# One part for layers 0 and 1, another for layer 2: a six-part graph pipeline with orders by phase

## What was changed

Part f is divided: g holds the first norm, L1 and the second norm; f holds L2 and the third norm. In iteration t part a now works on graph t+3, g on t+2, f on t+1, the others as before, so there are 20 iterations where there were 19. The score rows of f move from the tile that it shared with a and L1 to the one of b and c; on that tile the order within an iteration is c, f, then b's four heads. `ptb` gets two buffers, which c, f and b's heads take in turn. The orders of the engines now depend on the phase of the run (six strings per engine). To make room, `xte` and `xtf` are one tile, `hidden` lies inside `whf`, `pre` goes (the scaled head outputs go straight into `ht` or `ob`, and ELU works in place), `rzbf` keeps one head group, and the value bias is multiplied by Wo once at the start and added to the output bias, so that the evacuation of v is a copy. The broadcast row of b is made by a transposition with a strided output in place of a product with a permuted identity.

```diff
+def round_stages():
     s = [("norm", 0), ("xbo", 1), ("xpose", 1), ("qk", 1), ("v", 1)]
...
-    return s + [("zbc", 1), ("hattn", 1), ("oproj", 1), ("norm", 1),
-                ("xpose", 2), ("wh", 9), ("fbc", 9), ("exp", 9), ("ptrans", 9), ("attn", 9), ("norm", 2)]
+    return s + [("zbc", 1), ("hattn", 1), ("oproj", 1), ("norm", 1)]
...
-          "f": front_stages(),
+          "g": round_stages(),
+          "f": [("xpose", 2), ("wh", 9), ("fbc", 9), ("exp", 9), ("ptrans", 9), ("attn", 9), ("norm", 2)],
...
-AHEAD = {"a": 2, "f": 1, "b": 0, "c": -1, "e": -1}
-ITERATIONS = range(-2, B + 1)
+PE_TURNED = "afc"
+AHEAD = {"a": 3, "g": 2, "f": 1, "b": 0, "c": -1, "e": -1}
+ITERATIONS = range(-3, B + 1)
+BACK_ORDER = (("c", H3), ("f", 9), ("b", 0), ("b", 1), ("b", 2), ("b", 3))
+PHASES = ("begin", "first", "middle", "late", "last", "end")
 TURNS = {
-    "sp": "9f 2b 5f 2b 3f 4b 1e",
...
+    "middle": {
+        "sp": "7g 2b 3g 2b 4g 2b 3g 2b 1e",
+        "pe": "2f 4c 1g 1f 1c 1b 1g 1c 3f 1g 1c 1g 1f 1b 3g 1c 1g 2c 1g 1c 1g 1f 1c 1b 1f 1b 1g 1f 2b 2f 2b 1g 1e "
+              "3b 1e 1f 1e 2b 1e 1g 2b 3g 4b 1e 2b 1e 1g 1b 1a 1b 1g 1b 1a 1b 1a 1b 1a 3b 1a 2b 2g 2a 1g 1a 1g 1b "
+              "2a 2b",
...
+def phase(t):
+    if t <= 0:
+        return "first" if t == 0 else "begin"
+    return "middle" if t < B - 2 else ("late", "last", "end")[t - B + 2]
...
-        xtf = sb("xtf", [P, K, N])
+        xtg = sb("xtg", [P, K, N])
+        v = sb("v", [P, T, D])
+        xte = xtf = sb("xtf", [P, K, N])
         whf = sb("whf", [P, T, D + 2])
-        ptf = sb("ptf", [P, T, G4, HG, T, Q])
+        hidden = whf[:, :, :].rearrange("p t n -> p (t n)")[:, 0:K * N].rearrange("p (k n) -> p k n", k=K)
+        ptg = sb("ptg", [P, T, G4, HG, T, Q])
...
-        ptb = sb("ptb", [P, G4, T, T, Q])
+        ptb = sb("ptb", [P, 2, G4, T, T, Q])
...
-            tiles["a"], tiles["c"] = tiles["f"], tiles["b"]
+            tiles["a"], tiles["f"], tiles["c"] = tiles["g"], tiles["b"], tiles["b"]
...
+        back = [(p, t + AHEAD[p], h) for t in ITERATIONS for p, h in BACK_ORDER if 0 <= t + AHEAD[p] < B]
...
+        def back_pt(part, b, h):
+            return ptb[:, back.index((part, b, h)) % 2]
+        def before_in_ptb(part, b, h):
+            n = back.index((part, b, h))
+            return back[n - 2] if n >= 2 else None
...
+                        if part in "fbc":
+                            if before_in_ptb(part, b, h):
+                                sp.wait_ge(*used(*before_in_ptb(part, b, h)))
+                            dst = back_pt(part, b, h)
...
-                    if part == "b":
-                        last = pe.matmul(job.bank[:, :].rearrange("p (c j s) -> p j c s", c=G4, j=T)[:, t], column,
-                                         ident_cs[:, :], start=True, stop=True)
+                    if part in PE_TURNED:
+                        last = turn(job, t * P, column)
                     else:
-                        last = turn(job, t * P, column)
+                        last = pe.transpose(job.bank[:, :].rearrange("p (c j s) -> p j s c", c=G4, j=T)[:, t], column,
+                                            ident[:, :])
...
+                        if part == "f" and b >= 3:
+                            act.wait_ge(*net_done(b, "w1"))
+                        elif part == "e" and b + 2 < B:
+                            act.wait_ge(*layer_2_done(b, "wh"))
...
+                        if b + 2 < B:
+                            act.wait_ge(*layer_2_done(b, "attn"))
...
-                            dve.tensor_tensor(whf[:, 2 * n:2 * n + 2, 0:D],
-                                              job.bank[:, :].rearrange("p (t n) -> p t n", t=2),
-                                              BV[:, :].unsqueeze(1).broadcast_to([P, 2, D]),
-                                              ALU.add).then_inc(job.drained, 1)
+                            dve.tensor_copy(v[:, 2 * n:2 * n + 2, :],
+                                            job.bank[:, :].rearrange("p (t n) -> p t n", t=2)).then_inc(job.drained, 1)
```

More of the change, by code:

```diff
@@ L68, with turns @@
           "e": [("xpose", 4), ("w1", 4), ("w2", 4), ("norm", 3), ("norm", 4), ("store", 4)]}
-AHEAD = {"a": 2, "f": 1, "b": 0, "c": -1, "e": -1}
-ITERATIONS = range(-2, B + 1)
-TURNS = {
[10 rows of a table removed]
-}
-def turns(engine):
-    return [turn[-1] for turn in TURNS[engine].split() for _ in range(int(turn[:-1]))]
+PE_TURNED = "afc"
[3 more added lines that the diff above has]
+PHASES = ("begin", "first", "middle", "late", "last", "end")
+TURNS = {
+    "begin": {
[12 rows of a table added]
+    },
+    "first": {
[13 rows of a table added]
+    },
+    "middle": {
[12 rows of a table added]
+    },
+    "late": {
[12 rows of a table added]
+    },
+    "last": {
[13 rows of a table added]
+    },
+    "end": {
[13 rows of a table added]
+    },
+}
+def phase(t):
+    if t <= 0:
+        return "first" if t == 0 else "begin"
+    return "middle" if t < B - 2 else ("late", "last", "end")[t - B + 2]
+def turns(engine, t):
+    return [turn[-1] for turn in TURNS[phase(t)][engine].split() for _ in range(int(turn[:-1]))]
 def take_turns(engine, steps):
@@ L96, in take_turns @@
         parts = {p: steps(p, t + AHEAD[p], STAGES[p]) for p in STAGES if 0 <= t + AHEAD[p] < B}
-        for p in turns(engine):
+        for p in turns(engine, t):
             next(parts.get(p, iter(())), None)
@@ L144, in place_jobs @@
         parts = {p: fillings(p) for p in STAGES if 0 <= t + AHEAD[p] < B}
-        for p in turns("pe"):
+        for p in turns("pe", t):
             for key in next(parts.get(p, iter(())), ()):
@@ L255, in probs_at @@
         def probs_at(part, h):
-            return ROUNDS * HG if part == "f" else T * head_index(part, h)
-        def recip_index(part, h):
-            return K if part == "f" else head_index(part, h)
+            return T * head_index(part, h)
         def which(part, h):
-            return {"a": 1, "f": 0, "b": h % 2, "c": 2}[part]
+            return h % 2 if part == "b" else 0
         def zbuf(part):
             return Z[part]
-        def pt(part, h):
-            tiles = ptb[:, :, :, :, :] if part == "c" else ptf[:, which(part, h)]
-            return tiles.rearrange("p a t j r -> p (a t j r)").rearrange("p (j n) -> p j n", j=T)
+        front = [key for b in range(B) for key in [("a", b, 0)] + [("g", b, q) for q in range(ROUNDS)]]
@@ new lines, in graph_layers, with before @@
+        back = [(p, t + AHEAD[p], h) for t in ITERATIONS for p, h in BACK_ORDER if 0 <= t + AHEAD[p] < B]
+        number_in_s = {key: n for users in (front, back)
+                       for n, key in enumerate(key for key in users if key[0] not in PE_TURNED)}
+        def before(part, b, h):
+            users = front if part in "ag" else back
+            n = users.index((part, b, h))
+            return users[n - 1] if n else None
+        def back_pt(part, b, h):
+            return ptb[:, back.index((part, b, h)) % 2]
@@ new lines, in before_in_ptb, with pt, layer_2_done, net_done @@
+        def before_in_ptb(part, b, h):
+            n = back.index((part, b, h))
+            return back[n - 2] if n >= 2 else None
+        def pt(part, b, h):
+            return ptg[:, 1] if part == "a" else back_pt(part, b, h)
+        def layer_2_done(b, stage):
+            job = jobs["f", b + 2, stage, 9, T - 1 if stage == "wh" else K - 1]
+            return job.full, job.count
+        def net_done(b, stage):
+            job = jobs["e", b - 3, stage, 4, K - 1]
+            return job.full, job.count
@@ L273, in turn_number, with used @@
         def turn_number(part, b, h):
-            return (H3 if part == "b" else ROUNDS) * b + h
+            return number_in_s[part, b, h]
+        def used(part, b, h):
+            job = jobs[part, b, "attn", h, 0 if part == "a" else K - 1]
+            return job.full, job.count
         def before_in_z(part, b, h, t):
[L281 to L295, removed]
-                return None
-            else:
-                before = jobs["c", b - 1, "ptrans", H3, t]
@@ L299, in before_in_z @@
-            return before.full, before.count
+            last = before(part, b, h)
+            if last is None:
+                return None
+            if last[0] in PE_TURNED:
+                job = jobs[last[:2] + ("ptrans", last[2], t)]
+                return job.full, job.count
+            return turned(last[0], turn_number(*last), t)
         def turned(part, n, t):
-            return (s_turned_b if part == "b" else s_turned_f), T * n + t + 1
+            return (s_turned_g if part in "ag" else s_turned_b), T * n + t + 1
@@ L305, in moved @@
         def moved(part, n, half):
-            return (s_moved_b if part == "b" else s_moved_f)[half], 16 * G4 * (n + 1)
+            return (s_moved_g if part in "ag" else s_moved_b)[half], 16 * G4 * (n + 1)
         def slope(part):
@@ L361, in steps @@
                 for stage, h in stages:
```

(127 more changed lines are left out.)

165 lines of the change are left out of this document (85 added, 80 removed), and 80 rows, old and new, of the table TURNS.

## What the kernel has to compute

```python
x = layernorm(x + concat(softmax(masked(leaky(f1 + f2))) @ h, h))     # L0: h = x @ W, 128 wide, one head
x = layernorm(x + softmax(masked(q @ k.T * s)) @ v @ Wo.T + bo)       # L1: 8 heads of 32, q/k/v with biases
x = layernorm(x + softmax(masked(leaky(e_src + e_dst))) @ (x @ W))    # L2: one head of 256
h = concat([elu(gat(x, W3[i], a3[i])) for i in range(4)])             # L3: four heads of 256
o = elu(gat(h, W_out, a_out))                                         #     output layer, 1024 -> 256
x = layernorm(x + layernorm_affine(relu(o @ w1 + b1) @ w2 + b2 + o))
```

## The kernel as it stood

| | |
|---|---|
| median of 3 runs | 2624.84 us (2621.85 to 2625.81) |
| the profiled execution | 2615.55 us, span 2613.7 us |
| TensorE busy | 2289.8 us, 88% of the span |
| VectorE busy | 1796.1 us, 69% |
| ScalarE busy | 1536.1 us, 59% |
| GpSimd busy | 259.6 us, 10% |
| DMA, mean share of 16 engines | about 36%, 87 GB/s |
| mean granted TensorE clock | 0.956 of full speed |

### Profiler output for the unedited kernel

The page is one execution under the profiler, slowest core; times in us unless marked ns, Lnnn a source line. Parts: engine busy times, 40 slices in busy tenths (PEclk is TensorE's granted clock), DMA queues, the critical chain, the costliest instruction groups (busy, mean ns, idle before and its releaser), DMA issues. The chain is left out here.

```text
span 2613.7 us, 34564 instructions
## 1 busy us (share of the span) xinstructions
PE 2289.8 (88%) x10892; PEld 1501.9 (57%) x10892; DVE 1796.1 (69%) x4497; ACT 1536.1 (59%) x3461; POOL 259.6 (10%) x184
## 2 busy tenths in 40 slices
PE   7568989899898989999898989989899998978875
PEld 5244656556475656657565665747566574745634
DVE  3548587776868777686877777686776768676342
ACT  2427476674748566574847657484765748465432
POOL 0000101001010100111010100101010010101000
PEclk7679999999999999999999999999999999989898
DMA  5406153342616244251615334161433416143020
GB/s 160 112 24 146 41 122 72 92 107 57 143 40 142 53 111 100 65 129 33 158 45 120 82 80 114 38 157 49 113 81 81 114 44 150 41 113 81 25 49 16
DMA packets 231764, 228.68 MB, mean 87 GB/s; under 512 B 26272, under 2 KB 226208, under 8 KB 231200
## 3 DMA queue, kind: packets, MB, share of 16 engines
q1 hardware_dynamic: 231584, 226.48, 36.2%
HBM read 16.66 MB, written 8.39 MB: 10 GB/s over the span
## 5 line engine op out<-in xcount | busy, mean ns | idle before, releaser
L560 PE MATMUL b_ring<-ptb,whb 128*128 128x512 f32 x1024 | 476.1, 612 | 70.8 <-issue 51.6
L736 ACT ACTIVATE Zf<-Zf,GQ 128x512 f32<-128x512 f32 x512 | 364.8, 714 | 133.9 <-DVE GQ L923 133.9
L933 DVE STREAM_TRANSPOSE Sf<-Zf 128x512 f32<-128x512 f32 x512 | 336.4, 690 | 90.1 <-DMA ptf<-Sf 83.6
L560 PEld LDWEIGHTS b_ring<-ptb,whb 128*128 128x128 f32 x1024 | 190.7, 195 | 298.5 <-issue 298.5
L923 DVE CUSTOM_DVE_ANT_1 Zf<-s_ring,mask 128x512 f32<-128x512 f32 x512 | 322.6, 681 | 57.5 <-PE s_ring L576 57.4
L496 PE MATMUL b_ring<-W,xtb 128*128 128x258 f32 x1024 | 278.4, 407 | 69.3 <-ACT Zb L717 39.5
L496 PEld LDWEIGHTS b_ring<-W,xtb 128*128 128x128 f32 x1024 | 187.5, 197 | 180.5 <-ACT Zb L717 46.0
L725 ACT ACTIVATE Zb<-Zb,Gb 128x512 f32<-128x512 f32 x320 | 229.4, 722 | 53.1 <-DVE Gb L915 52.7
L702 ACT ACTIVATE whb<-b_ring 128x258 f32<-128x258 f32 x320 | 117.7, 379 | 231.8 <-PE b_ring L506 184.5
L717 ACT ACTIVATE Zb<-b_ring,whb 128x512 f32<-128x512 f32 x320 | 199.7, 688 | 56.2 <-issue 24.1
L506 PE MATMUL b_ring<-W,ht 128*128 128x258 f32 x1024 | 228.1, 380 | 3.8 <-DVE pre L990 3.8
(11 more groups left out here) (125 smaller groups left out, 3689.1 us busy)
## 6 DMA issues: line engine op xcount, KB each, us to landing
ptf<-Sf SPq DMA_DIRECT2D x1024, 128.0 KB, 2.7
ptb<-Sb SPq DMA_DIRECT2D x512, 128.0 KB, 2.7
x_in<-x_dram SPq DMA_DIRECT2D x16, 512.0 KB, 3.5
out_dram<-ob SPq DMA_DIRECT2D x16, 512.0 KB, 2.6
W<-w_dram SPq DMA_DIRECT2D x2, 1024.0 KB, 11.8
Zb<-adj_dram SPq DMA_DIRECT2D x1, 1024.0 KB, 6.3
ht<-w3t_dram SPq DMA_DIRECT2D x1, 1024.0 KB, 7.2
ht<-w4t_dram SPq DMA_DIRECT2D x1, 1024.0 KB, 9.7
```

Source lines behind the costliest of these rows:

```text
L560: last = pe.matmul(job.bank[:, :], whb[:, h % 2, j, k * P:(k + 1) * P], ptb[:, :, :, j, :].rearrange("p a t r -> p t a r"), start=j == 0, ...
L736: act.activation(z, z, ACT.Exp, bias=GQ[:, q % 2, g:g + 1], scale=-1.0, accum_out=zs1[:, t, HG * m + g:HG * m + g + 1]).then_inc(probs["f" ...
L933: dve.transpose(S[part][:, half, :, tile].rearrange("p c j r -> p c (j r)"), by_c(Z[part][:, t])).then_inc(turned(part, n, t)[0], 1)
```

## Measured

The kernel now needs 0.71% less time.

| kernel | median | runs |
|---|---|---|
| before | 2624.84 us | 5 runs, 2615.8 to 2628.39 |
| after | 2606.88 us | 5 runs, 2596.86 to 2607.94 |

The ratio is 0.9929, with a 95% interval of 0.9903 to 0.9955: about 18 us faster. The title puts layers 0 and 1 into one part. In the kernel they are two: after the change layer 0 is part a, layer 1 is part g and layer 2 is part f; what the change divides is the part that held layers 1 and 2.

A forecast was written before the change was run, and what follows sets the result against it. The prediction took TensorE to bound the full iterations, with only its idle time to be won. Terms of -42 (waits), -20 (start) and +12 us (end) summed to -50 us: 2575 us, range 2520 to 2635.

The forecast's parts named there:

- The bad case of the forecast: New strings fit no better, old waits return elsewhere, shared tiles add 15 us, drain 20 us: about 2655 us; slower given 0.16.
- Fewer waits in the middle: Full iterations: half of four TensorE waits gone over 16 graphs, 57 us, less 15 us of new waits: 42 us won.
- The broadcast costs the same by either way: Heads' broadcast: transposition should cost what the product does, 281 ns each, so the change removes no TensorE work.
- TensorE bounds the full iterations: From 340 to 2300 us one graph takes 151 us; no other engine is near full, only TensorE's idle time can be won.
- 20 us won in the fill: At the start, L1 of graph 1 runs beside L2 of graph 0, winning 20 of 88 us idle.
- 12 us given back in the drain: At the end, the iteration before last has lost the L1 work that filled it, costing 12 us.
- The second buffer lets a head's blocks move before the last head is used: Heads' turned blocks: a second buffer gives freer order; no size of its own was given.

## Afterwards

### Why the direction was right and the gain less than half of the forecast

The forecast was 50 us faster, 2575 us with a range of 2520 to 2635, and the median is 2606.88 us. The time lies inside the range, but the gain is 18 us. The main cause of the outcome is a trade: each graph in the steady middle takes 3.8 us less in the traces (147.2 against 151.0), and fill and drain together take 34.4 us more. Run on four graphs, where there is hardly a middle, the kernel after took 843.44 us and the kernel before 806.88 us, so there the ends cost 36.6 us. A graph more costs (2624.84 - 806.88) / 12 = 151.5 us before and (2606.88 - 843.44) / 12 = 147.0 us after. As an estimate from these two sizes, the change pays only from 12 or 13 graphs on (4 + 36.6 / 4.5). The bad case of the forecast has a slip that changes nothing: 15 and 20 us on 2625 are 2660 us and not 2655.

**Fewer waits in the middle: right in direction, too small in size, and only in part the reason.** The forecast took half of four waits of TensorE as gone (for ScalarE's leaky scores, for VectorE's scaled head outputs, for GpSimd's spread reciprocals and for ScalarE's turned rows) and 15 us of new ones, 42 us net over sixteen graphs or 2.6 us for each. Measured were 3.8 us for each by the traces (42.2 us in eleven graphs) and 4.5 us by the difference of the runs of sixteen and four graphs. The four waits fell much further than by half, from 78.8 to 16.1 us in eleven graphs, but two others, for score banks that VectorE still reads and for a head's reciprocals, rose from 1.6 to 51.1 us. Net that is 13 us, under half of the 29 us that the forecast gives for eleven graphs. All idle time of TensorE fell by 15.1 us there; the other 27.1 us are less busy time, which the forecast did not count. With the old product for the broadcast put back into the kernel after, the middle wins 38.7 us, 27.0 us of it idle and 11.7 us busy. Of the busy part 9.3 us are in the products that project the heads: as many as before, and 399 ns each where they took 407 ns. That the term came near the measured size is luck in part.

**The broadcast costs the same by either way: wrong, and harmless.** The forecast compared 281 ns for a product with a like duration for a transposition and read 416 records in thirteen graphs as 416 products. There are 16 products for a graph, each recorded as two instructions; the transposition is recorded as one. TensorE's work did fall. But with the transposition put alone into the kernel before, the time was 2624.49 us (ratio to the kernel before 1.0011), and with the product put back into the kernel after it was 2604.98 us (ratio 0.9934, where the kernel after has 0.9929). No part of the gain that these runs can resolve comes from it (their intervals reach about 0.2% to either side): 14.1 us less busy time in eleven graphs turned into 20.8 us more idle time, 13.4 us of it ahead of the products that need a head's moved blocks.

**TensorE bounds the full iterations: too simple.** It is busy 92% of the time in the steady middle, and taking work off it moved nothing. TensorE is where the waits of all chains meet, and with less work it only came earlier to waits that other engines and the moves of turned blocks end. The Trainium skill, "Perfetto Trace Analysis", section "Identifying the Most-Contended Engine", warns that matmul busy share is not a good measure of how near a kernel is to the limit. The trace is in line with the warning: the share here was 92% before (1528.61 of 1661.1 us), and 14.1 us less of it bought no time. What ate the saving here were waits.

**20 us won in the fill: wrong, it lost 53.5 us.** This is the step that cost the forecast its size: for fill and drain together it had 8 us won, and the runs show 34 to 37 us lost. It counted the work of another graph that would run beside layer 2 of the first graph, and not that the first graph waits for it. The norms of the first two graphs, before:

```profile
L1029 DVE TENSOR_SCALAR xf<-yf,MVf,RSf x8: 397/406/2447, 132.2 to 277.1; 128x256 f32<-128x256 f32 x8
L1029 DVE TENSOR_SCALAR xb<-yf,MVf,RSf x8: 403/408/415, 163.5 to 313.6; 128x256 f32<-128x256 f32 x8
```

And after, where the last line is the residual sum at the end of layer 1:

```profile
L1195 DVE TENSOR_SCALAR xf<-xg,MVg,RSg x8: 398/402/1273, 127.1 to 236.6; 128x256 f32<-128x256 f32 x8
L1195 DVE TENSOR_SCALAR xb<-xf,MVf,RSf x4: 407/408/409, 223.3 to 226.8; 128x256 f32<-128x256 f32 x4
L1264 DVE TENSOR_TENSOR xg<-s_ring,xg x4: 691/692/692, 121.5 to 229.8; 128x512 f32<-128x512 f32 x4
```

Layer 1 of the first graph ends at about the same time, 132.2 before and 127.1 after. From there to the norm that hands it to the four heads takes 31 us before (to 163.5) and 96 us after (to 223.3), because layer 2 of the first graph is interleaved with all eight rounds of layer 1 of the second, and each engine keeps to its order. VectorE after, in order of time, shows it at the last sum of layer 2 and at the norm behind it:

```profile
182.74 0.88 DVE L1146 SCALAR_TENSOR_TENSOR xf<-s_ring,RZf,xf 128x256 f32<-128x256 f32 x2 [0.77 <-PE s_ring L687]
223.30 0.41 DVE L1195 TENSOR_SCALAR xb<-xf,MVf,RSf 128x256 f32<-128x256 f32 x1
```

The norm starts 40 us behind the sum; before, it started 4 us behind it (sums from 155.9 to 159.7 us, norm at 163.5 us). In between VectorE works on the last four rounds of scores of the second graph. The first broadcast of a head starts at 201.3 us before and at 263.7 us after, and the first store comes at 463.5 and at 517.0 us. Part of that is work moved ahead: up to the first store TensorE is busy 34.6 us more. But it is also idle 18.9 us more. The strings written for the first iterations delay it no more than the string of the middle does: with that one in all phases the norm starts at 223.3 us again and the first store comes at 519.1 us. Whether another order could let the first graph pass earlier was not tried.

**12 us given back in the drain: the wrong sign, and still no comfort.** The drain from the twelfth store on is 19.1 us shorter, since part of its work was done in the fill: TensorE is busy 26.1 us less there. That does not pay for the 53.5 us, since it is also idle 7.0 us more, probably for want of another graph's layer 1, and its granted clock is 0.89 where it was 0.93. Of the 34.4 us that fill and drain lose together, 25.8 us are idle and 8.6 us busy time of TensorE, with 73 instructions fewer. With one string for all phases the kernel took 2623.72 us, as before the change; the strings by phase save about 17 us, 10.7 us of it in the drain.

**The second buffer lets a head's blocks move before the last head is used: worth 18 us, and not where the forecast put it.** With the heads and layer 2 kept to one buffer, and the output layer to the other, the kernel took 2624.78 us against 2606.88. But in its middle a graph took only 0.5 us more; 13 us of the loss are in fill and drain. In the middle TensorE's idle time ahead of the heads' attention products is the same before and after, 33.8 and 34.1 us in eleven graphs; the profile names the move of the blocks as the end of 7.4 us of it before and of none after, and nothing as the end of the rest.

What stays open is how the gain of the middle, 3.5 us for each graph with the same broadcast on both sides, is split between the division of the front part, the new strings and the smaller edits. The strings name a part that the old structure does not have, so one was not tried without the other. The value bias taken out of an evacuation, the head outputs scaled in place and the smaller tile of reciprocals were not tried alone either; in eleven graphs VectorE is busy 22.7 us less and GpSimd 15.4 us less than before.

### What to carry to other kernels

When a pipeline over few items is made one stage deeper, count fill and drain as its price: here 36.6 us at four items, against 4.5 us won for each item more. A run on a quarter of the items, beside the full one, gives both terms. Before pricing work taken off an engine that looks full, ask which wait stands behind it: if that wait is released by another chain, the saved time comes back as waiting.

### What the runs showed of the hardware

A product in float32 of 128 x 128 by 128 x 128 is recorded as two instructions with a weight load of 190 ns each, the transposition of the same shape as one, with a load of 137 ns (512 and 256 records for the same 256 broadcasts).

The transposition came with a lower granted clock over whole runs: 0.945 to 0.952 with it and 0.953 to 0.956 with the product in the new kernel, and 0.950 to 0.955 (mean of ten 0.952) against 0.952 to 0.959 in the old one; a value between 0.5 and 1 is a mean over stretches at 1.2 and at 2.4 GHz. The differences are small beside what else moves the clock. In the fill the new kernel gets 0.86 with the transposition and 0.89 with the product, but half of that gap arises before the first broadcast of a head (263.7 us). The first 127 us with the transposition, then with the product:

```profile
0.00:127.00 127.00, 82.27 (x414) 54.53 (x415) 60.08 (x154) 47.10 (x114) 7.45 (x13) 0.73 0.51 140
0.00:127.00 127.00, 81.97 (x416) 55.05 (x417) 60.24 (x155) 47.15 (x114) 8.11 (x15) 0.78 0.50 140
```

The clock is a possible further reason why the removed work bought no time. The attention products of the heads took 611 ns each in the middle with the transposition and 601 ns with the product in the old kernel, 613 and 602 ns in the new one. Their median is 592 ns in all four, and the longest took 1193 and 1194 ns with the transposition, twice the median, against 1071 and 1061 ns with the product. The Trainium skill, "TensorE: Matmul & The Clock Gate", section "Part 4: PE-mode transpose", says that a transposition does not count as activity for the clock in the way that a product does. These clocks agree with it, but they do not prove it, since fewer instructions also mean more idle time.
